# Routed experts: turning half of the activations by a transfer, and issuing the stage's plain transfers from ScalarE

### What is the reference?

```python
for e in range(E):                       # E = 8, INTER = 512, hidden size 256
    mask = (expert_ids == e)[:, None]
    f1 = permuted * mask @ w1[e]
    g, u = jnp.split(f1, 2, axis=-1)
    act = jax.nn.silu(g) * u
    out = out + jnp.where(mask, act @ w2[e], 0.0)
```

### What was edited?

The high half no longer goes through TensorE and PSUM: SyncE issues a transposing transfer from `ahi` to `actT`'s first half. TensorE turns only `alo`, and `act_out` copies 512 columns in place of 1024. ScalarE now issues the store of the block's result, the store of a chunk of products and the load of a chunk of keys, at the end of its own step.

```diff
 # SyncE
+            def turn_high(n, u, nr):
+                if nr >= 2:
+                    alone(sp, y_done, n + (U_ROUTED - 1))
+                alone(sp, ahi_ready, n + (U_ROUTED + 1))
+                sp.dma_start(actT[u][:, 0, :].rearrange("p (c r) -> p c r", c=INTER // P), ahi[u][:], transpose=True).then_inc(high_turned[u], 16)
...
             def rows_step(n, nr):
                 if nr + 2 < BLK:
                     next_rows(n + 2, nr % 2)
-                if 0 <= nr - 2 < BLK:
-                    store_rows(n - 2, nr % 2)
-                m, mr = n - (KV_LAG + 2), nr - (KV_LAG + 2)
-                if 0 <= mr < CHUNKS:
-                    store_products(m, mr % 2)
-                    if mr + 2 < CHUNKS:
-                        load_keys(m + 2, mr % 2)
+                if nr < BLK:
+                    turn_high(n, nr % 2, nr)
 # ScalarE
-                a.activation(actT[u][:].rearrange("p h i -> p (h i)"), ps[:, 5, :].bitcast(F16), ACT.Copy).then_inc(at_ready, 1)
+                a.activation(actT[u][:, 1, :], ps[:, 5, :].bitcast(F16)[:, 0:INTER], ACT.Copy).then_inc(at_ready, 1)
...
             def routed_step(n, nr):
                 u = nr % 2
                 if nr < BLK:
                     expert_act(n + U_ROUTED, u)
-                if nr < BLK:
-                    expert_hi(n + U_ROUTED, u, False)
+                    expert_hi(n + U_ROUTED, u, False, n * 8 - 8 * u if nr >= 2 else None)
                 if 0 <= nr - 1 < BLK:
                     act_out(n - 1, 1 - u)
                 if 0 <= nr - 2 < BLK:
                     y_out(n - 2, u, nr - 2)
+                    store_y(n - 2, u)
+                m, mr = n - KV_AT, nr - KV_AT
+                if 0 <= mr < CHUNKS:
+                    store_products(m, mr % 2)
+                    if mr + 2 < CHUNKS:
+                        load_keys(m + 2, mr % 2)
 # TensorE
-                for half, src in enumerate((ahi, alo)):
-                    for ic in range(INTER // P):
-                        at_i = half * INTER + ic * P
-                        mm = pe.transpose(ps[:, 5, :].bitcast(F16)[:, at_i:at_i + P], src[u][:, ic * P:(ic + 1) * P], ident16)
+                for ic in range(INTER // P):
+                    at_i = slice(ic * P, (ic + 1) * P)
+                    mm = pe.transpose(ps[:, 5, :].bitcast(F16)[:, at_i], alo[u][:, at_i], ident16)
...
             def routed_down(n, u, off, nr):
+                alone(pe, high_turned[u], n * 8 + (16 - 8 * u))
                 pe.wait_ge(at_ready, n + 1)
```

More of the change, by code:

```diff
@@ L53 @@
 KV_LAG = 3
+KV_AT = KV_LAG + 2
 F2 = 512
@@ L404, in build @@
         at_full, at_ready = sem("at_full"), sem("at_ready")
+        high_turned = [sem(f"high_turned{i}") for i in range(2)]
         xs_loaded = [sem(f"xs_loaded{i}") for i in range(2)]
@@ L629, in load_rows @@
                 sp.dma_start(xsT[u][:], x_rows[bass.ds(n * P, P), :], transpose=True).then_inc(xs_loaded[u], 16)
-            def store_rows(n, u):
-                sp.wait_ge(ys_ready, n + 1)
-                sp.dma_start(y_rows[bass.ds(n * P, P), :], ys[u][:]).then_inc(y_stored[u], 16)
             sp.wait_ge(rows_scattered, 16 * TOPK * B)
@@ L641, in next_rows @@
                 load_rows(n, u)
[L643 to L648, removed]
-            sp.wait_ge(late_lo, SHG * CH)
-            load_keys(0, 0)
-            load_keys(1, 1)
+            sp.wait_ge(late_lo, SHG * CH)
+            for u in range(2):
+                sp.dma_start(ks[u].rearrange("p b i -> p (b i)"), t["keys"][u]).then_inc(ks_loaded[u], 16)
+            def turn_high(n, u, nr):
[3 more added lines that the diff above has]
+                sp.dma_start(actT[u][:, 0, :].rearrange("p (c r) -> p c r", c=INTER // P), ahi[u][:], transpose=True).then_inc(high_turned[u], 16)
             def rows_step(n, nr):
@@ L656, in rows_step @@
                     next_rows(n + 2, nr % 2)
-                if 0 <= nr - 2 < BLK:
-                    store_rows(n - 2, nr % 2)
-                m, mr = n - (KV_LAG + 2), nr - (KV_LAG + 2)
-                if 0 <= mr < CHUNKS:
-                    store_products(m, mr % 2)
-                    if mr + 2 < CHUNKS:
-                        load_keys(m + 2, mr % 2)
[L665 to L672, removed]
+                if nr < BLK:
+                    turn_high(n, nr % 2, nr)
+            routed_loop(sp, rows_step)
             sp.wait_ge(y_done, U_LATE)
@@ L919, in expert_act, with expert_hi @@
                 a.activation(sil[u][:], ps[:, 2 * u, :], ACT.Silu, scale=QUNIT).then_inc(sil_ready, 1)
-            def expert_hi(idx, u, freed):
+            def expert_hi(idx, u, freed, turned=None):
                 if freed:
                     a.wait_ge(y_done, idx - 1)
+                if turned is not None:
+                    alone(a, high_turned[u], turned)
                 a.wait_ge(act_ready, idx + 1)
@@ L952, in y_out, with store_y, load_keys, store_products @@
                 a.activation(ys[u][:], ps[:, 6 + u, 0:D], ACT.Copy).then_inc(ys_ready, 1)
+            def store_y(n, u):
+                a.wait_ge(ys_ready, n + 1)
+                a.dma_start(y_rows[bass.ds(n * P, P), :], ys[u][:]).then_inc(y_stored[u], 16)
+            def load_keys(m, u):
+                a.dma_start(ks[u].rearrange("p b i -> p (b i)"), t["keys"][bass.ds(m, 1)].rearrange("a p x -> p (a x)")).then_inc(ks_loaded[u], 16)
+            def store_products(m, u):
+                a.wait_ge(kvs_ready, m + 1)
+                a.dma_start(kv_rows[bass.ds(m, 1)].rearrange("a p x -> p (a x)"), kvs[u][:].rearrange("p b x -> p (b x)")).then_inc(kv_stored[u], 16)
             def routed_step(n, nr):
@@ L963, in routed_step @@
                     y_out(n - 2, u, nr - 2)
-            routed_loop(a, routed_step)
+                    store_y(n - 2, u)
[4 more added lines that the diff above has]
+                        load_keys(m + 2, mr % 2)
+            lo, hi = KV_AT, CHUNKS + KV_AT - 2
+            for n in range(lo):
+                routed_step(n, n)
+            with a.Fori(0, (hi - lo) // 2) as i:
+                for o in range(2):
+                    routed_step(2 * i + (lo + o), lo + o)
+            for n in range(hi, BLK + 2):
+                routed_step(n, n)
             with a.Fori(0, GROUPS - SHG) as i:
```

### Where does the old version spend its time?

One profiled execution on the slowest core, in us unless ns is written; L12 is line 12 of the kernel. 1 busy time (PEld: TensorE's weight loads), 2 busy tenths in 40 slices (PEclk: granted clock), 3 DMA queues, 4 the chain that ended last, 5 costly groups with the idle time before them and its releaser, 6 DMA issues.

```text
span 776.1 us, 19035 instructions
## 1 busy us (share of the span) xinstructions
PE 680.2 (88%) x5965; PEld 461.9 (60%) x5966; DVE 509.2 (66%) x1130; ACT 438.3 (56%) x837; POOL 340.1 (44%) x338
## 2 busy tenths in 40 slices
PE   3679999999999599989999999989997999567785
PEld 2457767767766456545666666655565899334443
DVE  6768878887885786533233232325777888878885
ACT  3468877887878455425555555553333433047774
POOL 3046556666667007710334444305750566214442
PEclk9789999999999589999999999999999999759999
DMA  6633434334340004421455554527651450000011
GB/s 191 199 111 97 136 117 125 102 118 117 99 125 3 22 22 146 143 73 48 130 175 155 162 170 151 176 92 246 209 176 49 150 183 1 0 1 13 22 35 42
DMA packets 76116, 83.99 MB, mean 108 GB/s; under 512 B 28578, under 2 KB 61218, under 8 KB 76068
## 3 DMA queue, kind: packets, MB, share of 16 engines
q1 hardware_dynamic: 72996, 74.98, 31.5%
q0 software_dynamic: 3072, 8.39, 3.2%
HBM read 43.90 MB, written 29.10 MB: 94 GB/s over the span
## 4 chain that ended last, share of the span: by engine, by line
PE 57%; DVE 21%; issue 8%; ACT 7%; DMA 3%; DVEq 1%; SPq 1%; POOL 1%; ACTq 1%; PEldq 0%; POOLq 0%; PEld 0%
PE ps L1642 5%; PE ps L1644 5%; PE ps L1643 5%; PE ps L1761 5%; PE ps L1692 5%; PE ps L1694 4%; PE ps L1693 4%; DVE smax L1150 3%; PE ps L1762 2%; PE ps L1704 2%; PE ps L1569 2%; PE ps L1584 2%; PE ps L1585 2%; PE ps L1571 2%; PE ps L1549 2%
## 5 line engine op out<-in xcount | busy, mean ns | idle before, releaser
L731 POOL TENSOR_TENSOR plo<-probs,phi 128x512 f16<-128x512 f32 x96 | 115.8, 1215 | 85.9 <-ACT probs L883 85.2
L1282 DVE SCALAR_TENSOR_TENSOR act<-ps,sil 128x512 f32<-128x512 f32 x71 | 49.0, 690 | 121.0 <-ACT sil L919 120.9
L880 ACT ACTIVATE phi<-ps 128x512 f16<-128x512 f32 x128 | 77.5, 605 | 35.0 <-PE ps L1585 33.2
L919 ACT ACTIVATE sil<-ps 128x512 f32<-128x512 f32 x71 | 42.3, 595 | 94.2 <-PE ps L1694 56.6
L773 POOL TENSOR_TENSOR kvs<-wstage 128x512 f32<-128x512 f32 x32 | 42.2, 1319 | 112.3 <-DMA wstage<-in_keys 79.6
L1150 DVE TENSOR_REDUCE smax<-ps 128x4 f32<-128x512 f32 x128 | 85.7, 680 | 7.7 <-PE ps L1571 7.6
L925 ACT ACTIVATE ahi<-act 128x512 f16<-128x512 f32 x71 | 44.7, 630 | 60.8 <-DVE act L1282 60.8
L883 ACT ACTIVATE probs<-ps 128x512 f32<-128x512 f32 x128 | 77.2, 603 | 1.4 <-POOL plo L731 1.4
L1286 DVE TENSOR_TENSOR alo<-act,ahi 128x512 f16<-128x512 f32 x71 | 49.4, 695 | 43.1 <-ACT ahi L925 43.1
L1692 PE MATMUL ps<-whi,xsT 128*128 x156 | 59.9, 384 | 4.1 <-issue 4.0
L1569 PE MATMUL ps<-mqk,c 128*128 128x512 f16 x128 | 50.3, 393 | 13.8 <-DMA qst<-zeros 8.7
(11 more groups left out here) (251 smaller groups left out, 2013.8 us busy)
## 6 DMA issues: line engine op xcount, KB each, us to landing
wstage<-in_experts SPq DMA_DIRECT2D x32, 384.0 KB, 3.3
kv_rows<-kvs SPq DMA_DIRECT2D x32, 384.0 KB, 2.5
kv<-kv_rows SPq DMA_DIRECT2D x16, 768.0 KB, 4.4
y_rows<-ys SPq DMA_DIRECT2D x39, 128.0 KB, 1.7
x_rows<-zeros SPq DMA_DIRECT2D x7, 640.0 KB, 4.8
wstage<-in_experts SPq DMA_DIRECT2D x16, 192.0 KB, 2.4
ctxT<-in_ctxT SPq DMA_DIRECT2D x8, 256.0 KB, 2.8
qst<-qhi SPq DMA_DIRECT2D x16, 128.0 KB
```

The source lines that it names most:

```text
L731: pool.tensor_tensor(plo[:, tr % 4, :], probs[:, tr % 2, :], phi[:, tr % 4, :], ALU.subtract).then_inc(plo_ready[0], 1)
L880: a.activation(phi[:, tr % 4, :], ps[:, 2 + tr % 2, :], ACT.Exp, scale=SCALE)
```

### How long did it take before?

| what | before |
|---|---|
| time, median of 3 runs | 775.19 us |
| the profiled execution's own time | 778.03 us |
| its span in the profile | 776.1 us |
| TensorE busy in the span | 680.2 us (88%) |
| ScalarE busy in the span | 438.3 us (56%) |
| first to last weight matmul of `routed_up` (39 blocks) | 346.1 to 515.6 us |
| TensorE busy from 430 to 460 us | 30.00 of 30.00 us, granted clock 1.00 |
| ScalarE busy from 430 to 460 us | 16.07 of 30.00 us |
| DMA engines' mean busy share from 430 to 460 us | 0.53 |
| transposing load of a block's rows, 39 times | 2.7 us from issue to landing |
| load of a chunk of keys, 32 times | 2.1 us from issue to landing |

### What was expected?

TensorE bounded the stage at 4.36 us a step; ScalarE was to pace at 2.76 + 0.17 + 1.56 + 0.05 = 4.54 us. Losing 32 x 0.18 = 5.8 us less 1.5 us gave 4.3 us net: 779.5 us, range 766 to 786 us.

### Faster or slower?

The edit cost 2.2% of the run time.

The changed kernel took 792.98 us (median of 4 runs, 789.7 to 797.14) against 775.12 us for the kernel before: a ratio of 1.0215, 95% interval 1.019 to 1.024, so about 18 us slower. The profiled execution after was the slowest of the four (797.14 us; the one before took 778.03 us), which makes the difference of the two profiles 19.1 us.

The account below looks back on a forecast made before the run.

Parts of the forecast that it names:

- ScalarE as the new pace: 32 steps with chunks: ScalarE's step of 4.54 us exceeds TensorE's 4.14 and the former 4.36; 4.3 us lost net.
- the three issues and the next dispatch: End of ScalarE's step: three issues at 0.52 us each, 1.56 us, behind all activations, plus 0.05 us for the next dispatch.
- 2.76 us of activations: ScalarE from start of sil to end of ys: 3.17 us before, with actT's copy shrinking from 1.01 to about 0.60 us.
- The turned half comes in time: Turned high half wanted two steps after the activation, about 6 us after ahi; a same-size transposing transfer lands in 2.7 us.
- The other side: ScalarE's issues hold its sequencer only 0.33 us or less each, step 4.0 us, TensorE paces: 767 us; faster by over 0.3%: 0.38.
- 39 x 0.22 = 8.6 us of transposes: TensorE, 39 blocks: four of eight transposes removed save 0.22 us each block; if TensorE still paces, the kernel takes 766.6 us.

### Why was the prediction wrong?

**The direction and the cause were right, the size was not.** Slower was forecast (at a chance of 0.46, with 0.38 for faster), 779.5 us in a range of 766 to 786 us, with ScalarE as the new pace because its sequencer works in order. The kernel took 792.98 us. The main cause of the measured outcome is the place of ScalarE's three issues, one behind the other at the end of its step: with the store and the load of a chunk issued instead in the gap in which ScalarE waits for VectorE, and all else as changed, the kernel took 774.01 us (775.66 us for the kernel before beside it). With the issues moved to ScalarE and nothing turned by a transfer it took 792.29 us.

**The term that was mis-sized: the three issues and the next dispatch.** The forecast step was 2.76 us of activations + 0.17 us until the first issue + 1.56 + 0.05 us of issues = 4.54 us. Measured: 2.82 + 0.18 + 2.05 = 5.05 us. The 1.61 us were SyncE's spacing of before carried over to ScalarE, and that was sound for ScalarE alone: with the issues moved and no turning transfer, first issue to next sil took 1.62 us. Beside the turning transfer it took 2.05 us. The sum is steep there, as only the excess over TensorE's pace counts: it was forecast at 0.18 us a step (4.54 against 4.36) and came out at 0.62 us (half of 10.09 - 8.85 us, the time of two steps in the loop after and before), and over 15 such pairs that makes 18.7 us.

What stretched the issues is only half settled. With the row load made plain, so that one transposing issue was left in SyncE's step, they took 1.82 us on average: the issue of a chunk's load fell to 0.36 us, that of its store, which comes just behind a turning issue of SyncE, stayed at 0.40 us and more. Why it does was not found.

**The turned half comes in time: right.** It was said to be wanted some 6 us after ahi and to land in 2.7 us. It landed in 2.6 us, and in the steps without chunks, where it runs too, a step took 4.12 to 4.13 us, as forecast for TensorE (4.14).

**The other side, 767 us if TensorE goes on pacing, had a wrong sum.** It took 39 x 0.22 = 8.6 us of transposes for time. With just these transposes taken away and no transfer changed, the kernel took 774.61 us, 2.05 us less. TensorE was busy 30.00 of 30 us before, but matmuls' ends in the profile overlap the next start, and the starts showed a hole of 0.25 us at the end of each second step even then, where matmuls with w2 otherwise start 0.11 us apart. With four transposes fewer this hole was 0.56 to 0.64 us. The unrolled steps did fall from 4.35 to 4.12 us, but a pair of steps of the loop, which took 8.85 us before, took 8.88 us with the transposes taken away (in an execution of 778.92 us) and 8.78 us with the whole change and the chunk's issues in ScalarE's gap. So the low end of the range stood on time that the loop does not give back.

**Who issues mattered by its sequencer's time.** Three issues were 2.05 us of a 5.04 us step on ScalarE; with the turning transfer added and all five issues of a step left to SyncE, SyncE's step was 4.65 to 5.09 us, TensorE waited for rows, and the kernel took 789.53 us. The Trainium skill, "DMA: Bandwidth & Descriptors", section "Issuing engines are not separate DMA queues", says that initiating transfers on several engines only saves the time on the sequencer, "which is usually small relative to the DMA itself". That it is sequencer time which moves agrees with this case; that it is small does not hold here, where the turning transfer lands 2.6 us after its issue began and 1.19 us of that are SyncE's.

### What carries over to other kernels?

An engine's step is its busy time *plus* the waits inside it *plus* each issue of its sequencer that falls in none of these waits; ScalarE set the pace here while it was busy for 11.69 of 30 us. Put issues where the engine waits for another one anyway, and price them with the other issuers' traffic beside them. Before counting removed TensorE work as time, compare the *starts* of matmuls at the end of a loop's body: a busy share of 100% hid holes of 0.25 us, and holes that widened or opened took back three quarters of the gain (6.5 of 8.6 us).

### What did the runs show of the hardware that was not expected?

- At the end of TensorE's loop body of two steps there is a hole between the last matmul's start and the next one's of 0.25 us, and of 0.56 to 0.64 us with four transposes less per step. In the unrolled steps at the stage's start (4.35 us before, 4.12 us then) the saving was whole. The traces show what it is made of: from the start of the branch at the loop's end to the next matmul's start TensorE's sequencer takes 0.80 to 0.85 us in both kernels, 0.21 us of it the branch itself (first and last pass left out). Before, the branch began 0.56 to 0.60 us ahead of the last matmul's start; with four transposes less it began 0.21 to 0.24 us ahead (0.51 us in the one pass whose hole was 0.29 us). So the sequencer's time stayed, and less of it was hidden. Why the sequencer was less far ahead was not tried.
- An issue on ScalarE took 0.34 us of its own row, but 0.50 to 0.58 us for the chunk's store behind a turning issue that had ended 0.16 to 0.22 us before (kernel after). For this store overlap itself does not do it: with the chunk's issues in ScalarE's gap the store at 443.86 us took 0.35 us inside the row load's issue of 443.82 to 445.04 us.
- The transposing row load landed in 2.7 us with all transfers issued by SyncE (2.6 us with the turning transfer among them), and in 3.7 us with only the plain transfers moved to ScalarE: the longer landing goes with the second issuer and not with the second transposing transfer. What in the move makes it longer was not tried.
